# Routing's begin on ScalarE and in column groups, with hedgehog's reciprocal roots written in place

## The chip, the cores and the metric

The kernel runs on one core of one Trainium2 chip. The metric is the device time of one execution in microseconds (us). TensorE (PE, with its weight loads PEld), VectorE (DVE), ScalarE (ACT), GpSimd (POOL) and SyncE's DMA queue (SPq) each run a list of instructions in order and wait for each other through semaphores.

## The reference, cut to what matters

Four sublayers act on x of 8 batches x 512 tokens x 256 channels. Each adds to x the layer norm of what a branch makes of x. Three matter here: the third sublayer (linear attention, `hh` below), whose branch reads the normalised rows, and the fourth, a mixture of experts.

```python
x = x + _layernorm(_L1_attn_ref(_layernorm(x), ...))
x = x + _layernorm(_L1_ffn_ref(_layernorm(x), wg, w1, w3, w2))

def _L1_ffn_ref(x, wg, w1, w3, w2):
    xt = x.reshape(4096, 256)
    scores = softmax(xt @ wg, axis=-1)                 # 8 experts
    top_scores, sel = top_k(scores.T, 1024)            # 1024 tokens for each expert
    routed = xt[sel.reshape(-1)] * top_scores.reshape(-1, 1)
    ...
```

"Routing's begin" is all from the fourth sublayer's layer norm to the logits `xt @ wg`.

## The kernel before, in words

x stays in SBUF, 128 tokens on the partitions, as 8 batches of TT = 4 tiles of 128x256. Four stages follow each other: `gau` (to about 297 us of the trace), `mix` (to about 400), `hh` (to 738), `moe` (739 to 1167), then `close`. The first three share one program block; a barrier of all engines stands between them and `moe`. The order on each engine is written by hand.

**Norm.** `tile_stats` (L126) is one bn_stats for each tile, `whole_stats` (L131 to L142) seven small 128x4 operations on VectorE, four of them with both inputs in SBUF (three tensor_tensor, then a square). `root` (L148) raises the variance to -1/2 on GpSimd. `root_shift` adds `shift` = -mean x rstd (L154), so that ScalarE can normalise a tile with one activation (`scaled`, L158); `apply` (L171) does that on VectorE.

**hh.** `body(b)` handles tiles t = 0 to 3 of batch b; four engines are interleaved in it. Call tile (b, t) g = 4b + t. VectorE: `totals(g+1)` (L1316, L1319), `low_yT` (L1300), at t = 2 `hold_rstd` (L1254: copies `rstd` into `rs`, 128x4), `project(g+2)` (L1306 to L1312: reads `rs`, gives pmax and pmin), two masked scores (L1348), `divide`, at t = 0 `whole_stats` for batch b+1, at t = 1 `low_xT`, one `tile_stats` for batch b+2, `rest_tile` (at t = 1 with the whole statistics of the branch's output), and the state. GpSimd: `share` (L1100, 128x1024), `args` (L1091, L1094), at t = 0 `fetch` (L1112) and from b = 2 `rest_add` (L1106), at t = 1 the root for b+1, at t = 2 `root_shift` of the branch's norm, which ScalarE's `norm_o` waits for (L158). TensorE: transposes of the features, `project` and `values`, scores (L1441, L1446), `out`, L1512 and L1517 with the masked scores, then L1526.

The end of hh on VectorE is `low_yT(NG-2)`, `divide(NG-1)`, `low_yT(NG-1)`, and two `rest_tile`.

**moe, begin.** VectorE computes statistics and rows z of a batch (into `zbuf`), GpSimd the root, TensorE transposes z (`trans_z`, L2013, 8 transposes), ScalarE moves them to SBUF (L1743), TensorE makes the logits (`logit`, L2021): for each of 4 tiles 2 products with z as the stationary side (128x128) and `wg` as 8 moving columns. SyncE issues small loads, the first expert's weights (`load(0)`, 3 x 512 KB), and then for each batch the rows z and a block of zeros, 512 KB each, to DRAM. A `zbuf` half may be written again once its DMA has landed. When all logits are there, VectorE takes the maxima (L1833), and softmax and the search for the thresholds follow.

Of the kernel before, what the change touches and what calls it, by code (L numbers as in the profile page):

```python
# [17 lines left out]
ALU = mybir.AluOpType  # L18
# [638 lines left out]
def mix_layer(nc, s, w, space):  # L657
# [47 lines left out]
    def gpsimd(pool):  # L705
# [14 lines left out]
        s.norm.ahead_root(pool, s, 2)  # L720
# [290 lines left out]
def hedgehog_layer(nc, s, w, space):  # L1011
# [46 lines left out]
    fvar_ready, frstd_ready, rs_ready = sem("fvar_ready"), sem("frstd_ready"), sem("rs_ready")  # L1058
    rvar_ready, rrstd_ready, shift_ready = sem("rvar_ready"), sem("rrstd_ready"), sem("shift_ready")
    z_ready = sem("z_ready")  # L1060
    xT_done, xT_high, xT_low = sem("xT_done"), sem("xT_high"), sem("xT_low")
# [14 lines left out]
    out_program = HedgehogProgram()  # L1076

# [8 lines left out]
    def gpsimd(pool, mix_root, mix_done):  # L1086
# [31 lines left out]
        def body(b, first=False, second=False, last=False):  # L1118
            for t in range(TT):
# [33 lines left out]
        rest_add(B - 2)  # L1153
        root_shift(B - 1)
# [98 lines left out]
    def hold_rstd():  # L1253
        nc.vector.tensor_copy(rs[:, :], nm.rstd[:, :]).then_inc(rs_ready, 1)  # L1254

# [19 lines left out]
    def open_vector(dve):  # L1275
        dve.wait_ge(s.ahead_rstd, s.aheads)
        hold_rstd()
# [8 lines left out]
    def vector(dve, mix_stats, mix_rest):  # L1286
# [44 lines left out]
        def body(b, first=False, near=False, last=False):  # L1331
            for t in range(TT):
# [5 lines left out]
                if not (last and t >= TT - 2):  # L1338
                    if t == 2:
                        dve.wait_ge(v_ready, g + 2)  # L1340
                        dve.wait_ge(frstd_ready, b + 1)
                        hold_rstd()
# [34 lines left out]
        for t in range(TT):  # L1377
            front_tile(1, t)
        BODY = TT * 3 + 2 * Norm.STATS_STEPS
# [5 lines left out]
        divide(NG - 1)  # L1385
        low_yT(NG - 1)
# [165 lines left out]
    pr = out_program  # L1552
    pr.open_pool, pr.fill_pool, pr.gpsimd = open_pool, fill_pool, gpsimd
# [14 lines left out]
def moe(nc, s, w):  # L1568
# [6 lines left out]
    x, norms, bank, ident = s.x, (s.norm, s.norm2), s.bank, s.ident  # L1575
# [3 lines left out]
    with ExitStack() as ctx:  # L1579
# [14 lines left out]
        wg = sb("wg", [P, KC, NE])  # L1594
# [34 lines left out]
        var_ready, rstd_ready, z_ready = sem("var_ready"), sem("rstd_ready"), sem("z_ready")  # L1629
        zT_done, zT_ready, logits_done = sem("zT_done"), sem("zT_ready"), sem("logits_done")  # L1630
# [20 lines left out]
        rT_first = [bank[0], bank[1], bank[6], bank[7]]  # L1651
        b_list, b_order = bank[0][:, 0:W32], bank[0][:, W32:W32 + BLK]
# [12 lines left out]
        def _(sp):  # L1665
            sp.dma_start(wg[:, :, :], w["wg"].rearrange("(k p) n -> p k n", p=P)).then_inc(g_in, 16)
# [30 lines left out]
        def _(pool):  # L1697
            pool.memset(zeros[:, :, :], 0.0).then_inc(fill, 1)
            with pool.Fori(0, B // 2) as i:
                for par in range(2):  # L1700
                    pool.wait_ge(var_ready, 2 * i + par + 1)
                    norms[par].root(pool, rstd_ready)
# [34 lines left out]
        def _(act):  # L1737
            nc.scalar.preload_act_table(ACT.Exp)
            with act.Fori(0, B // 2) as i:
                for par in range(2):  # L1740
                    for k in range(KC):
                        act.wait_ge(zT_done, KC * (2 * i + par) + k + 1)
                        nc.scalar.activation(zbuf_t(par, k), bank[4 * par + k][:, :], ACT.Copy).then_inc(zT_ready, 1)  # L1743
# [60 lines left out]
        def _(dve):  # L1804
            steps = s.steps.on(dve)

            def stats(b, par):
                norms[par].stats(nc, steps, [tile_of(x, b, t) for t in range(TT)], var_ready)

            def norm(i, par):  # L1810
                b = 2 * i + par
                dve.wait_ge(rstd_ready, b + 1)
                dve.wait_ge(z_out[par], 16 * i)
                dve.wait_ge(zT_done, 2 * KC * i)
                for t in range(TT):
                    norms[par].apply(nc, zbuf(par, t), tile_of(x, b, t), t).then_inc(z_ready, 1)

            def norm_pair(i, last=False):

                stats(2 * i + 1, 1)  # L1820
                norm(i, 0)
                if not last:
                    stats(2 * i + 2, 0)
                norm(i, 1)

            stats(0, 0)
            steps.loop(0, B // 2 - 1, norm_pair, 2 * Norm.STATS_STEPS)
            norm_pair(B // 2 - 1, last=True)

            logits = bank[2][:, 0:GE].rearrange("p (g e) -> p g e", e=NE)  # L1830
            wide = [P, G_TILES, NE]
            dve.wait_ge(logits_done, B)
# [173 lines left out]
        def _(pe):  # L2006
            pe.wait_ge(g_in, 16)

            def trans_z(b, par):
                pe.wait_ge(z_ready, TT * b + TT)  # L2010
                for k in range(KC):
                    for t in range(TT):
                        last = nc.tensor.transpose(bank[4 * par + k][:, t * P:(t + 1) * P],  # L2013
                                                   zbuf(par, t)[:, k * P:(k + 1) * P], ident[:, :])
                    last.then_inc(zT_done, 1)

            def logit(b, par):
# [268 lines left out]
```

## Time and profile before

| | |
|---|---|
| median of 3 runs | 1209.4 us (1209.14 to 1209.53) |
| the profiled execution | 1210.68 us, span in the trace 1208.9 us |
| PE busy | 980.1 us (81%) |
| DVE busy | 865.8 us (72%) |
| ACT, POOL busy | 518.3 us (43%), 479.8 us (40%) |
| mean granted TensorE clock | 0.908 of 2.4 GHz |

Busy shares are means over stages with different limits, so the stages are read one by one below. "Granted clock" is 1.00 at 2.4 GHz and 0.50 at 1.2 GHz. Operations on one engine can overlap a little at their ends, so the distance from one start to the next is the better price of an operation in a row of them.

### The profile page before, as it was taken

The page shows a single profiled execution, that of the slowest core. Times are in us where ns is not written, and L with a number is a line of the kernel's source. Part 1 is how long each engine was busy: PE and PEld are TensorE (multiplying, and loading weights), DVE is VectorE, ACT ScalarE, POOL GpSimd, SP SyncE. Part 2 cuts the span into 40 slices and gives each one's busy share as a digit, 9 for nine tenths or more (in the row PEclk, how much of TensorE's full clock was granted, in tenths as well). Part 3 has the DMA queues.
Part 4 walks back from the last instruction along what each step waited for, and adds up shares of the span by engine and source line. Part 5 has one row for each costly group of instructions (what it writes and reads, how often), then busy time and mean ns, then how long its engine had stood idle before and what let it go on. Part 6 is the DMA issues. An engine that isn't in the chain of part 4 may idle for free. (4 is left out here: it accounts for less than half of the span.)

```text
span 1208.9 us, 23595 instructions
## 1 busy us (share of the span) xinstructions
PE 980.1 (81%) x8771; PEld 799.1 (66%) x8803; DVE 865.8 (72%) x2122; ACT 518.3 (43%) x938; POOL 479.8 (40%) x396
## 2 busy tenths in 40 slices
PE   5999999998898799989898883921499999999910
PEld 4666666776676677767677762920388888888810
DVE  5688888888987788988888864567557656555326
ACT  3333433434575455555555552210144444445314
POOL 1212222222344445555555542100536676665234
PEclk9999999999998899999999995555699999999965
DMA  8100000000000000000000003700334354453255
GB/s 274 37 1 0 0 0 0 0 1 1 1 0 0 1 2 2 2 1 0 0 0 0 0 2 105 236 4 0 124 79 106 69 118 111 110 108 54 26 118 191
DMA packets 51725, 56.97 MB, mean 47 GB/s; under 512 B 11347, under 2 KB 43604, under 8 KB 51668
## 3 DMA queue, kind: packets, MB, share of 16 engines
q1 hardware_dynamic: 37794, 37.97, 9.6%
q0 software_dynamic: 12288, 17.05, 8.4%
q10 hardware_dynamic: 1586, 1.19, 0.3%
q8 instruction: 37, 0.61, 0.2%
q14 instruction: 20, 0.16, 0.0%
HBM read 35.09 MB, written 21.10 MB: 46 GB/s over the span
## 5 line engine op out<-in xcount | busy, mean ns | idle before, releaser
L148 POOL TENSOR_TENSOR ln_rstd<-ln_var,ln_mhalf 128x4 f32<-128x4 f32 x72 | 78.1, 1086 | 304.4 <-DVE ln_var L142 304.4
L1720 POOL DMA_INDIRECT acc_dram<-moe_o,moe_mine x64 | 107.4, 1679 | 111.6 <-ACT moe_o L1766 94.5
L1972 DVE TENSOR_TENSOR moe_h<-bank,moe_gate 128x512 f32<-128x512 f32 x64 | 44.2, 691 | 99.5 <-PE bank L87 99.5
L1100 POOL TENSOR_TENSOR hh_feat<-hh_ex,hh_rtot 128x1024 f32<-128x1024 f32 x32 | 62.0, 1936 | 120.4 <-DVE hh_rtot L1319 120.4
L1711 POOL DMA_INDIRECT moe_got<-z_dram,moe_mine x64 | 71.2, 1112 | 96.8 <-DVE moe_mine L1937 77.6
L85 PE MATMUL bank<-moe_rh,moe_wl 128*128 128x512 f32 x256 | 101.9, 398 | 1.5 <-issue 1.5
L86 PE MATMUL bank<-moe_rl,moe_wh 128*128 128x512 f32 x256 | 100.3, 392 | 0.0
L87 PE MATMUL bank<-moe_rh,moe_wh 128*128 128x512 f32 x256 | 100.2, 392 | 0.0
L1776 ACT ACTIVATE moe_gate<-bank 128x512 f32<-128x512 f32 x64 | 38.3, 598 | 84.5 <-PE bank L87 84.5
L85 PE MATMUL bank<-moe_wh,moe_hl 128*128 128x256 f32 x256 | 72.9, 285 | 0.0
L87 PE MATMUL bank<-moe_wh,moe_hh 128*128 128x256 f32 x256 | 72.4, 283 | 0.0
L86 PE MATMUL bank<-moe_wl,moe_hh 128*128 128x256 f32 x256 | 72.4, 283 | 0.0
L85 PEld LDWEIGHTS bank<-moe_rh,moe_wl 128*128 128x128 f32 x256 | 48.4, 189 | 11.7 <-issue 1.8
L126 DVE BATCH_NORM_STATS2 ln_stats<-x 128x6 f32 (+1 forms) x128 | 46.4, 413 | 12.3 <-PEq L971 7.3
L87 PEld LDWEIGHTS bank<-moe_rh,moe_wh 128*128 128x128 f32 x256 | 48.3, 189 | 10.3
L86 PEld LDWEIGHTS bank<-moe_rl,moe_wh 128*128 128x128 f32 x256 | 48.5, 190 | 9.5
L1205 ACT ACTIVATE hh_att<-bank 128x512 f32<-128x512 f32 x64 | 34.8, 596 | 41.1 <-PE bank L1446 41.0
L86 PEld LDWEIGHTS bank<-moe_wl,moe_hh 128*128 128x128 f32 x256 | 49.1, 192 | 0.3
L85 PEld LDWEIGHTS bank<-moe_wh,moe_hl 128*128 128x128 f32 x256 | 49.0, 192 | 0.3
L87 PEld LDWEIGHTS bank<-moe_wh,moe_hh 128*128 128x128 f32 x256 | 49.0, 192 | 0.0
L1091 POOL TENSOR_TENSOR hh_ex<-hh_p,hh_pmax 128x512 f32<-128x512 f32 x32 | 34.8, 1087 | 32.8 <-DVE hh_pmax L1311 30.9
L1766 ACT ACTIVATE moe_o<-bank 128x512 f32<-128x512 f32 x32 | 19.1, 598 | 65.3 <-PE bank L87 65.3
(286 smaller groups left out, 3049.0 us busy)
## 6 DMA issues: line engine op xcount, KB each, us to landing
moe_raw<-in_w SPq DMA_DIRECT2D x24, 512.0 KB, 5.1
x<-in_x SPq DMA_DIRECT2D x8, 512.0 KB, 12.0
z_dram<-moe_o SPq DMA_DIRECT2D x8, 512.0 KB, 3.8
acc_dram<-moe_zeros SPq DMA_DIRECT2D x8, 512.0 KB, 4.6
cl_y<-acc_dram SPq DMA_DIRECT2D x8, 512.0 KB, 4.4
out<-cl_y SPq DMA_DIRECT2D x8, 512.0 KB, 3.0
moe_got<-z_dram,moe_mine POOLq DMA_INDIRECT x64, 2.8
acc_dram<-moe_o,moe_mine POOLq DMA_INDIRECT x64, 3.8
```

Of the source, the lines that this page charges most:

```text
L85: nc.tensor.matmul(out, sl, mh, start=first, stop=False)
L86: nc.tensor.matmul(out, sh, ml, start=False, stop=False)
L87: return nc.tensor.matmul(out, sh, mh, start=False, stop=last)
L126: steps.did(nc.vector.bn_stats(self.st[:, t, :], tile))
L148: pool.tensor_tensor(self.rstd[:, :], self.var[:, :], self.mhalf[:, :], ALU.pow).then_inc(rstd_ready, 1)
L1091: pool.tensor_tensor(ex[:, :, 0, :], p[:, :, :], pmax[:, :, :].to_broadcast([P, 2 * HEADS, HD]), ALU.subtract).then_inc(arg_ready, 1)
L1100: pool.tensor_tensor(feat[:, par, :].rearrange("p (h e) -> p h e", e=HD), ex[:, :, :, :].rearrange("p h s e -> p (h s) e"), rtot[:, :, :]. ...
L1205: nc.scalar.activation(att[:, r, :, :], b_sc[r][:, :].rearrange("p (c i) -> p c i", c=FC), ACT.Relu).then_inc(odd_ready, 1)
L1711: pool.indirect_dma_start(got[:, e % 2, j, :], None, s.z_dram, rows_of(e, j))\
L1720: pool.indirect_dma_start(s.acc_dram, rows_of(e, j), o[:, j, :], None, compute_op=ALU.add)\
L1776: nc.scalar.activation(gate[:, q % 2, :], bank[2 + q % 2][:, :], ACT.Silu).then_inc(gate_ready, 1)
L1972: nc.vector.tensor_tensor(h[:, q % 2, :], bank[4 + q % 2][:, :], gate[:, q % 2, :], ALU.mult)\
```

## The change

In hh: GpSimd writes the root straight into `rs` (`row_root`), after waiting until the projections and values of the old batch have been read; `hold_rstd` is gone with its waits on VectorE. `whole_stats` for batch b+2 stands at t = 3, after the fourth `tile_stats`, in place of `whole_stats` for b+1 at t = 0 of the next body; the one for batch 1 stands ahead of `body(0)`. At hh's end VectorE computes the statistics of batches 0 and 1 for moe between `divide(NG-1)` and `low_yT(NG-1)`, and GpSimd their roots and shifts.

In moe's begin: ScalarE normalises all rows (`scaled`); VectorE has only the statistics of batches 2 to 7; logits are made for two batches at once: four products (2 batches x 2 halves of the channels) with `wg`, padded by zeros to 32 columns, as the stationary side and 512 tokens moving, each into its own 32 partitions of one bank (`across`); one copy to SBUF (`move_both`); then four products with a constant 128x16 matrix `pairs`, which add the halves and turn the result back. One load (`pairs`) and a wait for the zeroed `wg` are new in front of SyncE's queue. Loops over pairs of batches are written out.

```diff
+    def row_root(pool, var_ready, at):
+        pool.wait_ge(var_ready, at)
+        pool.tensor_tensor(rs[:, :], nm.var[:, :], nm.mhalf[:, :], ALU.pow).then_inc(rs_ready, 1)
...
                 if t == 1 and not last:
-                    pool.wait_ge(fvar_ready, b + 1)
-                    pool.wait_ge(rs_ready, b + 1)
-                    nm.root(pool, frstd_ready)
+                    pool.wait_ge(p_ready, TT * b + TT)
+                    pool.wait_ge(v_ready, TT * b + TT)
+                    row_root(pool, fvar_ready, b + 1)
...
         rest_add(B - 2)
+        for n, norm in enumerate(s.moe_norms):
+            pool.wait_ge(next_var, n + 1)
+            norm.root_shift(pool, next_rstd, n + 1, next_shift)
         root_shift(B - 1)
...
                     if t == 2:
-                        dve.wait_ge(v_ready, g + 2)
-                        dve.wait_ge(frstd_ready, b + 1)
-                        hold_rstd()
                         dve.wait_ge(rs_ready, b + 2)
...
-                if t == 0 and not last:
-                    nm.whole_stats(nc, steps, fvar_ready)
...
                 if not (near or last):
                     front_tile(b + 2, t)
+                    if t == TT - 1:
+                        nm.whole_stats(nc, steps, fvar_ready)
...
         divide(NG - 1)
+        for n, norm in enumerate(s.moe_norms):
+            norm.stats(nc, steps, [tile_of(x, n, t) for t in range(TT)], next_var, minus=True)
         low_yT(NG - 1)
...
+            sp.wait_ge(wg_clear, 1)
+            sp.dma_start(wg[:, :, 0:NE], w["wg"].rearrange("(k p) n -> p k n", p=P)).then_inc(g_in, 16)
+            sp.dma_start(pairs[:, :], w["pairs"]).then_inc(g_in, 16)
...
+            pool.memset(wg[:, :, :], 0.0).then_inc(wg_clear, 1)
             pool.memset(zeros[:, :, :], 0.0).then_inc(fill, 1)
+            for b in range(2, B):
+                pool.wait_ge(var_ready, b - 1)
+                pool.wait_ge(z_ready, TT * (b - 1))
+                norms[b % 2].root_shift(pool, rstd_ready, b - 1, shift_ready)
...
+            def norm(b):
+                par = b % 2
+                if b >= 2:
+                    act.wait_ge(shift_ready, b - 1)
+                    act.wait_ge(z_out[par], 16 * (b // 2))
+                    act.wait_ge(zT_done, KC * (b - 1))
+                for t in range(TT):
+                    norms[par].scaled(nc, zbuf(par, t), tile_of(x, b, t), t).then_inc(z_ready, 1)
...
+            norm(0)
+            norm(1)
+            for i in range(B // 2):
+                move_zT(2 * i)
+                if 2 * i + 2 < B:
+                    norm(2 * i + 2)
+                move_zT(2 * i + 1)
+                if 2 * i + 3 < B:
+                    norm(2 * i + 3)
+                move_both(i)
...
+            def across(i):
+                pe.wait_ge(g_in, 32)
+                pe.wait_ge(zT_ready, 2 * KC * (i + 1))
+                if i >= 2:
+                    pe.wait_ge(both_ready, i - 1)
+                for par in range(2):
+                    for k in range(KC):
+                        q = KC * par + k
+                        last = nc.tensor.matmul(b_across[i % 2][q * W32:(q + 1) * W32, :], wg[:, k, :], zbuf_t(par, k),
+                                                start=True, stop=True)
+                last.then_inc(across_done, 1)
+            def logit(i):
+                pe.wait_ge(both_ready, i + 1)
+                rows = b_logits[:, 2 * TT * NE * i:2 * TT * NE * (i + 1)].rearrange("p (r t e) -> p r t e", r=2, t=TT)
+                for t in range(TT):
+                    last = nc.tensor.matmul(rows[:, :, t, :], both[:, t * P:(t + 1) * P],
+                                            pairs[:, :].rearrange("p (r e) -> p r e", r=2), start=True, stop=True)
+                last.then_inc(logits_done, 1)
+            trans_z(0)
+            trans_z(1)
+            for i in range(B // 2):
+                if i + 1 < B // 2:
+                    trans_z(2 * i + 2)
+                across(i)
+                if i + 1 < B // 2:
+                    trans_z(2 * i + 3)
+                logit(i)
```

## Rows read from the trace of the kernel before

**Rows 1.** Windows by body of hh: length, busy PE, PEld, DVE, ACT, POOL (instructions), clock.
```profile
530.26:570.92 40.66, 35.68 (x596) 29.34 (x592) 34.67 (x72) 21.98 (x42) 21.54 (x17) 0.96 0.00 0
...
652.37:691.05 38.68, 34.32 (x596) 28.45 (x592) 33.24 (x69) 21.96 (x42) 21.53 (x17) 1.00 0.00 0
451.44:489.53 38.09, 34.90 (x620) 28.98 (x614) 32.56 (x73) 21.79 (x42) 19.16 (x16) 1.00 0.01 2
416.58:451.44 34.86, 30.16 (x533) 25.02 (x539) 30.77 (x59) 18.45 (x33) 18.00 (x14) 0.95 0.01 2
```

**Rows 2.** Timeline of DVE: start, duration, engine, line, operation, [idle before].
```profile
553.15 1.84 DVE L1254 COPY hh_rs<-ln_rstd 128x4 f32<-128x4 f32 x1
555.22 0.75 DVE L1306 SCALAR_TENSOR_TENSOR hh_p<-bank,hh_rs,hh_bias_wide 128x512 f32<-128x512 f32 x1 [0.23 <-DVE hh_rs L1254]
...
570.92 1.22 DVE L1316 TENSOR_REDUCE hh_tot<-hh_ex 128x64 f32<-128x1024 f32 x1 [0.52 <-ACT hh_ex L1174]
...
578.14 0.32 DVE L131 TENSOR_TENSOR ln_dif<-ln_stats 128x4 f32<-128x4 f32 x1
...
578.46 2.35 DVE L133 TENSOR_TENSOR ln_cv<-ln_stats 128x4 f32<-128x4 f32 x1
...
581.46 0.43 DVE L126 BATCH_NORM_STATS2 ln_stats<-x 128x6 f32 x1
```

**Rows 3.** Timeline of POOL in the same stretch.
```profile
553.03 1.94 POOL L1100 TENSOR_TENSOR hh_feat<-hh_ex,hh_rtot 128x1024 f32<-128x1024 f32 x1 [4.35 <-DVE hh_rtot L1319]
556.77 1.06 POOL L1091 TENSOR_TENSOR hh_ex<-hh_p,hh_pmax 128x512 f32<-128x512 f32 x1 [1.80 <-DVE hh_pmax L1311]
...
568.09 1.07 POOL L1094 TENSOR_TENSOR hh_ex<-hh_pmin,hh_p 128x512 f32<-128x512 f32 x1
...
578.38 2.40 POOL L1106 TENSOR_TENSOR x<-x,hh_zn 128x1024 f32 x1
```

**Rows 4.** Waits from 440 to 720: waiter, releaser, us in total, times, longest.
```profile
PE bank L1512 <- DVE hh_att L1348: 15.7, 16, 2.2
...
PE bank L1441 <- DVE hh_yT_low L1300: 12.7, 6, 2.3
```

**Rows 5.** Timeline of hh's end.
```profile
728.79 0.42 DVE L1300 TENSOR_TENSOR hh_yT_low<-bank,hh_yT_high 128x256 fp32r<-128x256 f32 x1 [0.95 <-ACT hh_yT_high L1158]
...
733.68 2.08 ACT L158 ACTIVATE hh_zn<-hh_o,ln_shift,ln_rstd 128x256 f32<-128x256 f32 x4 [2.95 <-POOL ln_shift L154]
```

**Rows 6.** Timeline of moe's begin.
```profile
739.56 1.40 DVE L126 BATCH_NORM_STATS2 ln_stats<-x 128x6 f32<-128x256 f32 x4 [7.35 <-PEq L971]
...
742.08 1.41 DVE L126 BATCH_NORM_STATS2 ln_stats<-x 128x6 f32 x4
...
744.73 1.81 SPq L1676 DMA_DIRECT2D moe_raw<-in_w  x3
...
755.77 1.38 DVE L171 TENSOR_SCALAR moe_o<-x,ln_mean,ln_rstd 128x256 f32 x4 [3.41 <-DMA z_dram<-moe_o]
...
763.98 3.42 PE L2021 MATMUL bank<-moe_wg,moe_got 128*128 128x8 f32 x16
...
767.25 1.95 PE L2013 MATMUL bank<-ident,moe_o 128*128 128x128 f32 x8
...
768.38 0.60 ACT L1743 ACTIVATE moe_got<-bank 128x512 f32<-128x512 f32 x1 [3.56 <-PE bank L2013]
...
790.90 0.42 DVE L1833 TENSOR_REDUCE moe_top<-bank 128x32 f32<-128x256 f32 x1 [13.88 <-PE bank L2021]
```

**Rows 7.** Timeline of PE in hh: 32 products into four groups of 32 partitions.
```profile
577.52 1.08 PE L1517 MATMUL bank<-hh_att,hh_v 128*32 128x128 f32 x32 [0.18 <-DVE hh_att L1348]
```

**Rows 8.** Timeline of PE in mix: eight 512-column float32 products at the full clock.
```profile
386.15 3.60 PE L885 MATMUL bank<-mix_xkT,mix_wk 128*128 128x512 f32 x8
```

**Rows 9.** Window of hh's end, columns as in Rows 1.
```profile
731.00:734.00 3.00, 0.00 (x0) 0.00 (x0) 1.08 (x8) 0.32 (x1) 1.22 (x2) 0.50 0.00 0
```

**Rows 10.** The page's DMA issues: count, KB each, median us from issue to landing.
```profile
z_dram<-moe_o SPq DMA_DIRECT2D x8, 512.0 KB, 3.8
```

More of the change, by code:

```diff
@@ L719, in gpsimd @@
         s.hh.fill_pool(pool)
-        s.norm.ahead_root(pool, s, 2)
+        s.hh.row_root(pool, s.ahead_var, 2)
         body(B - 2, last=True)
@@ L1275, in open_vector @@
     def open_vector(dve):
-        dve.wait_ge(s.ahead_rstd, s.aheads)
-        hold_rstd()
         low_xT(dve, 0, b_xT)
@@ L1378, in vector @@
             front_tile(1, t)
+        nm.whole_stats(nc, steps, fvar_ready)
         BODY = TT * 3 + 2 * Norm.STATS_STEPS
@@ L1552, in hedgehog_layer @@
     pr = out_program
+    pr.row_root = row_root
     pr.open_pool, pr.fill_pool, pr.gpsimd = open_pool, fill_pool, gpsimd
@@ L1568, in moe @@
 def moe(nc, s, w):
-    x, norms, bank, ident = s.x, (s.norm, s.norm2), s.bank, s.ident
+    x, norms, bank, ident = s.x, s.moe_norms, s.bank, s.ident
     GE = G_TILES * NE
@@ L1592, in moe @@
         o = sb("o", [P, BLK, D])
-        wg = sb("wg", [P, KC, NE])
+        wg = sb("wg", [P, KC, W32])
+        pairs = sb("pairs", [P, 2 * NE])
+        both = sb("both", [P, T])
         ones, below = sb("ones", [P, P], BF16), sb("below", [P, P], BF16)
@@ L1738, in _, with move_zT, move_both @@
             nc.scalar.preload_act_table(ACT.Exp)
[L1739 to L1743, printed above, removed]
+            def norm(b):
[6 more added lines that the diff above has]
+                    norms[par].scaled(nc, zbuf(par, t), tile_of(x, b, t), t).then_inc(z_ready, 1)
+            def move_zT(b):
+                if b >= 2:
+                    act.wait_ge(across_done, b // 2)
+                for k in range(KC):
+                    act.wait_ge(zT_done, KC * b + k + 1)
+                    nc.scalar.activation(zbuf_t(b % 2, k), bank[4 * (b % 2) + k][:, :], ACT.Copy).then_inc(zT_ready, 1)
+            def move_both(i):
+                act.wait_ge(across_done, i + 1)
+                if i > 0:
+                    act.wait_ge(logits_done, i)
+                nc.scalar.activation(both[:, :], b_across[i % 2][:, :], ACT.Copy).then_inc(both_ready, 1)
+            norm(0)
[8 more added lines that the diff above has]
+                move_both(i)
             act.wait_ge(shifted, 1)
@@ L1805, in _ @@
             steps = s.steps.on(dve)
[L1807 to L1830, printed above, removed]
+            for b in range(2, B):
+                if b >= 4:
+                    dve.wait_ge(shift_ready, b - 3)
+                norms[b % 2].stats(nc, steps, [tile_of(x, b, t) for t in range(TT)], var_ready, minus=True)
+            logits = b_logits[:, 0:GE].rearrange("p (g e) -> p g e", e=NE)
             wide = [P, G_TILES, NE]
-            dve.wait_ge(logits_done, B)
+            dve.wait_ge(logits_done, B // 2)
             steps.did(nc.vector.tensor_reduce(top[:, :, 0], logits, AX.X, ALU.max))
@@ L2015, in trans_z @@
                     last.then_inc(zT_done, 1)
-            def logit(b, par):
-                pe.wait_ge(zT_ready, KC * b + KC)
+            def across(i):
[4 more added lines that the diff above has]
+                for par in range(2):
+                    for k in range(KC):
+                        q = KC * par + k
+                        last = nc.tensor.matmul(b_across[i % 2][q * W32:(q + 1) * W32, :], wg[:, k, :], zbuf_t(par, k),
+                                                start=True, stop=True)
+                last.then_inc(across_done, 1)
@@ L2019, in logit @@
+            def logit(i):
+                pe.wait_ge(both_ready, i + 1)
+                rows = b_logits[:, 2 * TT * NE * i:2 * TT * NE * (i + 1)].rearrange("p (r t e) -> p r t e", r=2, t=TT)
                 for t in range(TT):
-                    for k in range(KC):
-                        last = nc.tensor.matmul(bank[2][:, bass.ds((TT * b + t) * NE, NE)], zbuf_t(par, k)[:, t * P:(t + 1) * P],
-                                                wg[:, k, :], start=k == 0, stop=k == KC - 1)
+                    last = nc.tensor.matmul(rows[:, :, t, :], both[:, t * P:(t + 1) * P],
+                                            pairs[:, :].rearrange("p (r e) -> p r e", r=2), start=True, stop=True)
@@ L2023, in logit @@
                 last.then_inc(logits_done, 1)
-            def pair(i, last=False):
-                trans_z(2 * i + 1, 1)
-                logit(2 * i, 0)
-                if not last:
-                    trans_z(2 * i + 2, 0)
-                logit(2 * i + 1, 1)
-            trans_z(0, 0)
-            with pe.Fori(0, B // 2 - 1) as i:
-                pair(i)
-            pair(B // 2 - 1, last=True)
+            trans_z(0)
[7 more added lines that the diff above has]
+                logit(i)
@@ L2216, in build @@
                     ("carry_on", np.tile(np.arange(G_TILES) > 0, (P, NE))),
+                    ("pairs", np.kron(np.kron(np.eye(2), np.ones((KC, 1))), np.eye(W32)[:, :NE])),
                     ("unit", np.tile(4.0 ** np.arange(ROUNDS - 1, -1, -1), (P, 1)))):
@@ L2240, in build @@
         s.norm, s.norm2, s.norm3 = Norm(sb), Norm(sb, "_2"), Norm(sb, "_3")
+        s.moe_norms = (s.norm, s.norm3)
         s.bank = [ctx.enter_context(nc.psum_tensor(f"bank{i}", [P, 512], F32)) for i in range(8)]
```

27 lines of the change are left out of this document (12 added, 15 removed).

## The prediction

> **What bounds the kernel now.** I read the windows by body of hh first, then the timelines of VectorE, GpSimd and TensorE over one body, the waits of hh, and last the timelines of hh's end and of moe's begin.
>
> In hh a middle body takes 40.7 us (four of them, bodies 2 to 5), with PE busy 35.7 and DVE 34.7 [rows 1]. Neither is full; they wait for each other in turns. Two of DVE's tiny operations explain much. The copy of `rs`, 128x4 elements, lasts 1.84 us [rows 2]: it starts 0.12 us after GpSimd's 1.94 us L1100 and ends with it, at 554.99 against 554.97 [rows 3]. L133, also 128x4, lasts 2.35 us and ends at 580.81, when GpSimd's `rest_add` (578.38 + 2.40) ends [rows 2, 3]. So DVE stands still behind GpSimd twice in a body. PE then waits for masked scores and for `yT_low`, up to 2.2 and 2.3 us at a time [rows 4], and in bodies 2 to 5 its granted clock falls to half once (0.96 as a mean, PE busy 35.7 where body 6, with the same 596 products, has 34.3 at 1.00) [rows 1].
>
> The Trainium skill, page "SBUF — State Buffer", section "Who interferes with whom", says that a GpSimd operation and a VectorE copy in its two-port mode, or one with two SBUF inputs, exclude each other for the whole instruction. By that rule the durations above are locks, and the trace agrees. The same rule speaks against a part of the change: sums that are moved next to another GpSimd operation would be held there (second rival).
>
> In moe's begin the last logits are there at 790.90 [rows 6]. From about 757 PE sets the pace at 5.0 us a batch: 1.95 for the transposes, 3.42 for 16 products of 8 columns, less their overlap at the ends; it is at half clock. Before that, rows of batch 2 wait until 755.77 for the DMA of batch 0's rows, which is queued behind 1.5 MB of weights.
>
> **hh, the body.** Removed at t = 2: copy and wait, 553.15 to 555.22, 2.07 us, in seven bodies [rows 2]. Removed at t = 0: 578.14 to 581.46, 3.32 us, in bodies 2 to 6; in body 0 about 2.0 and in body 1 1.3, where no `rest_add` runs. Added at t = 3, bodies 0 to 5: the same sums without the hold, 739.56 to 742.08 less 1.40 for four bn_stats [rows 6], 1.1 us; half of it fills the 0.52 us in which DVE now waits ahead of L1316 [rows 2]. The one ahead of body 0 lies in DVE's idle time there, about 1.7 us: nothing. GpSimd's root costs the same; its new waits (projections and values of tile 3 read) are over when `args` of t = 1 ends, so nothing queued behind it (`share` of t = 2) is later.
>
> What is late next? I walk body 3's tile 2 through, keeping all durations. `project` starts at 553.2 instead of 555.2. GpSimd is busy with L1100 to 554.97, so `args` starts at 555.1 instead of 556.77 [rows 3]: 1.6 gained; root, shift, two `zn`, `o` and the exponentials on ACT follow it, and DVE's next `totals` starts 2.1 earlier. PE loses its 2.1 us wait for masked scores down to about 0.3, and I expect the clock dip, which follows that wait, to go: 2.6 us gained for PE at the end of tile 3. Tile 3 gives back some on DVE (1.1 - 0.5) but DVE is then about level with PE. Tile 0: PE starts 2.6 earlier, the masked scores too, and DVE drops 3.3, so tile 1's `totals` starts 5.5 earlier, `yT_low` is there in time, and PE's 2.3 us wait in tile 1 goes. At the end of tile 1 PE is 5.1 and DVE 5.0 us earlier: a body of 35.7. The floor is PE's busy time at full clock, 34.3 [rows 1], and a fraction of a us a tile for masked scores, about 35.2. As GpSimd-ACT chains at t = 2 become tight I take 36.1, a gain of 4.6 in each of bodies 2 to 5, 18.4. Body 6 has no dip and no sums to take over: 38.7 to 35.4, 3.3. Body 1: 38.1 to 35.6, 2.5. Body 0: 34.9 with fewer products, its 4.1 us of removed DVE work half covered, 1.9. Sum **-26.1**; ends -18 and -31 (all at 35.2).
>
> **hh's end.** Two batches' statistics are put in front of `low_yT(NG-1)`. One costs 742.08 - 739.56 = 2.52 [rows 6], two 5.05. They start where the 0.95 us of idle time ahead of `low_yT` begins, at 727.84 [rows 5]. `low_yT` starts at 732.9 instead of 728.79: +4.1. Everything behind it hangs on it in one chain (out, move, statistics, root, `zn`, `rest_add`, barrier), so all of it counts. The last six products now run after 5 us without PE work; at 731 to 734 the clock is at half [rows 9], which doubles their 0.7 us: +0.8. GpSimd's two roots run before `root_shift(B-1)` and are done, since DVE's last statistics come over 3 us behind them: nothing. **+4.9** (4.1 to 5.2).
>
> **moe's begin.** Start at the old times. SyncE waits for a memset and issues one load more (three take 1.81 [rows 6]): +0.7 on `load(0)` (744.73 to 745.4) and on the rows of batch 0, which land at about 756.3 instead of 755.7. So normalising batch 2 begins at 756.3; up to there nothing is gained, though ACT has the rows of batches 0 and 1 by 745. `move_zT(1)` and with it `across(0)` are queued behind `norm(2)` on ACT. From there ACT sets the pace. For two batches: two `norm` of four activations (2.08 for four with a start-to-start of 0.5 [rows 5]), 4.1; four moves and one more at 0.5 to 0.6 [rows 6], 2.7; 6.8 to 7.0 a pair. PE needs 2 x 1.95, for `across` one 512-column product (3.60 / 8 = 0.45 at full clock [rows 8], 0.9 at half) if the four groups run side by side, and 4/16 of 3.42 for `logit` [rows 6], together 5.8. That they run side by side is what L1517 shows: 32 products of 128 columns in 1.08 us [rows 7], where one after another at 0.45/4 they would take 3.6. DVE (2.5 a batch) and GpSimd's root (two tiny operations a batch) keep ahead. DMA: one batch is 1 MB; batch b's rows must land while ACT does b+1 and the moves; issue to landing is 3.8 us [rows 10] against 3.5 to 5: just covered. Batch 7's rows are ready at 775.1, its transposes at 777.2, moves 777.9, `across` 779.1, copy 779.8, `logit` 781.0, against 790.9: **-9.8** (-6 if DMA landings tell, -11 at best). Afterwards the work is the same as before.
>
> **Sum.** -26.1 + 4.9 - 9.8 = -31.0. From the span 1208.9 that is 1177.9; the median of runs stands 0.5 above the span (the profiled execution's own time 1.8), so 1209.4 - 31.0 = **1178.4**.
>
> **Rivals.**
> 1. As forecast, 1178.4: chance 0.62.
> 2. The body shrinks less. The clock dip stays (1.4 us of PE time a body [rows 1]) or the moved sums meet `args`: today L1094 ends at 569.16 [rows 3], 0.8 us ahead of where the sums would stand (570.92 less the 0.52 idle and one bn_stats of 0.43 [rows 2]); in my walk the margin is 0.45. A miss holds DVE by up to 1.06. By the page's lock rule that would happen as soon as DVE is 0.5 us further ahead of GpSimd than I have it. Body 38: 4 x 2.7 + 4 = 15 instead of 26: 1189. Chance 0.20.
> 3. The column groups of 512 columns run one after another: `across` 3.6 instead of 0.9, PE 8.4 a pair, and ACT and PE then take turns; the logits are ready at about 790.8 and moe's begin gains nothing: 1188. Against it is L1517. Chance 0.07.
> 4. Better: all bodies at PE's floor, 1172. Chance 0.06.
> 5. **Slower.** The array, with fewer pauses in hh, is granted half clock for much longer. One stretch at half clock costs 1.4 us of PE time a body [rows 1]; the 31 us are eaten by 22 more of them in 274 us, at a mean clock of about 0.85 in hh, and beyond that the kernel is slower, 1215 at 26. Against it: in body 6 and body 1 PE is as busy as it gets and has 1.00. Chance 0.02.
> 6. The edits don't do what they say: the copy and L133 are not held by GpSimd but stand for a wait that the trace hides, and the next operation inherits it; with the tail's +4.9 and moe's -9.8, 1204 to 1209. Chance 0.03.
>
> **Numbers.** A measurement of this kernel tells apart about 0.2%, 2.4 us. The range must hold cases 1, most of 2 and 3, and most of 4: 1171 to 1191. Faster 0.95, same 0.02, slower 0.03 (case 5 and a part of 6).
>
> **What would show it.** In the profile after: bodies of hh at 35.5 to 36.6 us with clock 1.00 and no operation of 128x4 on DVE above 0.4 us; waits of L1512 and L1441 mostly gone; `low_yT(NG-1)` 5 us behind `divide`, with the last products at half clock; ACT's first row of batch 2 some 17 us behind the block's begin; pairs of batches 7 us apart, ACT without gaps; `across` about 1 us; the maxima 41.5 us behind the block's begin instead of 51.4. Wrong would be: an `across` of 3 us or more, a DVE operation of 1 us at t = 3, or ACT waiting for z_dram at every batch.

## The result, and the profile after

The changed kernel takes 1175.8 us (median of four runs, 1175.4 to 1178.5), the kernel before, beside it on the same chip, 1209.5 us: a ratio of 0.9723, 95% interval 0.9706 to 0.9741. Forecast were 1178.4 with a range of 1171 to 1191. The profiled execution has a span of 1173.8 us against 1208.9, so 35.1 us are to be placed (the medians differ by 33.7; the profiled execution of before was at 1210.7, 1.2 above its median). Between fixed points of the two traces:

| stretch | before | after | difference | forecast |
|---|---|---|---|---|
| hh, bodies 0 to 6 (first `hh_tot` of each) | 274.5 | 246.6 | -27.9 | -26.1 |
| from body 7 to moe's first instruction | 48.5 | 52.8 | +4.3 | +4.9 |
| moe's begin, to the maxima (`moe_top`) | 51.4 | 40.5 | -10.9 | -9.8 |
| from the maxima to the end | 418.0 | 418.9 | +0.9 | 0 |
| up to body 0 | 416.6 | 415.0 | -1.6 | 0 |

The last line is no part of the change for the most part: in the profiled execution of before, `mix`'s L885 already starts 1.2 us later than after (386.15 against 384.99), and run c below, whose code is that of before up to there, reaches body 0 at 415.6 instead of 416.6. The line above it isn't told from nothing either: in the runs below that leave `moe` as before (a, b and c) the same stretch takes 417.8, 419.5 and 418.1 us.

**hh's bodies.** Windows of the kernel after, by the same rule as [rows 1]: body 0, body 3, body 6, and last moe's begin. Columns: length, busy PE, PEld, DVE, ACT, POOL, clock, DMA share, GB/s.

```profile
415.03:447.82 32.79, 29.65 (x558) 24.47 (x561) 27.46 (x58) 18.62 (x34) 18.00 (x14) 1.00 0.01 2
519.25:555.04 35.79, 34.30 (x590) 28.41 (x593) 30.63 (x72) 21.97 (x43) 21.52 (x17) 1.00 0.00 0
626.57:661.61 35.04, 33.90 (x588) 28.16 (x590) 28.59 (x61) 21.82 (x42) 21.53 (x17) 1.00 0.00 0
714.40:754.92 40.52, 21.04 (x128) 14.24 (x128) 13.60 (x66) 27.19 (x53) 7.66 (x14) 0.74 0.79 255
```

A middle body takes 35.8 us instead of 40.7 [rows 1]. DVE is busy 4.0 us less, which is what the copy and the held sums cost, and PE 1.4 less, because the stretch at half clock is gone: 1.00 in place of 0.96. PE's 34.3 is now 96% of the body. The waits, 440 to 690 us (waiter, releaser, us, times, longest):

```profile
PE bank L1516 <- DVE hh_att L1349: 3.0, 15, 0.2
PE bank L1439 <- ACT hh_o L1167: 3.0, 6, 0.6
PE bank L1445 <- DVE hh_yT_low L1304: 1.7, 1, 1.7
```

The two waits of [rows 4], 15.7 and 12.7 us there up to 720 and 15.3 and 11.0 up to 690, are down to 3.0 and 1.7. A new one, up to 0.6 us once a body, is for ACT's `hh_o` at t = 2. VectorE's timeline shows why the old ones are gone (L133 is the sum that was held, L1310 the first use of `rs`):

```profile
536.43 0.16 DVE L133 TENSOR_TENSOR ln_cv<-ln_stats 128x4 f32<-128x4 f32 x1
...
539.46 0.74 DVE L1310 SCALAR_TENSOR_TENSOR hh_p<-bank,hh_rs,hh_bias_wide 128x512 f32<-128x512 f32 x1
...
553.74 0.17 DVE L131 TENSOR_TENSOR ln_dif<-ln_stats 128x4 f32<-128x4 f32 x1
553.82 0.16 DVE L132 TENSOR_TENSOR ln_sum<-ln_stats 128x4 f32<-128x4 f32 x1
553.90 0.15 DVE L133 TENSOR_TENSOR ln_cv<-ln_stats 128x4 f32<-128x4 f32 x1
...
555.04 1.22 DVE L1320 TENSOR_REDUCE hh_tot<-hh_ex 128x64 f32<-128x1024 f32 x1
```

And GpSimd's, in the same body:

```profile
526.25 2.39 POOL L1112 TENSOR_TENSOR x<-x,hh_zn 128x1024 f32 x1
...
533.50 1.02 POOL L1082 TENSOR_TENSOR hh_rs<-ln_var,ln_mhalf 128x4 f32<-128x4 f32 x1
...
549.15 1.93 POOL L1106 TENSOR_TENSOR hh_feat<-hh_ex,hh_rtot 128x1024 f32<-128x1024 f32 x1 [4.32 <-DVE hh_rtot L1323]
551.24 1.06 POOL L1097 TENSOR_TENSOR hh_ex<-hh_p,hh_pmax 128x512 f32<-128x512 f32 x1 [0.17 <-POOL hh_feat L1106]
552.26 1.06 POOL L1100 TENSOR_TENSOR hh_ex<-hh_pmin,hh_p 128x512 f32<-128x512 f32 x1
```

The sum that took 2.35 us under `rest_add` [rows 2, 3] takes 0.15: at t = 3 the first of the three sums starts 0.42 us after GpSimd's last operation has ended (552.26 + 1.06). GpSimd itself is as busy as before, 21.5 us.

What PE's new wait for `hh_o` hangs on stands in the same body at t = 2 (GpSimd, then ScalarE, then PE):

```profile
542.52 1.06 POOL L1100 TENSOR_TENSOR hh_ex<-hh_pmin,hh_p 128x512 f32<-128x512 f32 x1
543.53 1.01 POOL L148 TENSOR_TENSOR ln_rstd<-ln_var,ln_mhalf 128x4 f32<-128x4 f32 x1
544.62 0.20 POOL L154 TENSOR_TENSOR ln_shift<-ln_mean,ln_rstd 128x4 f32<-128x4 f32 x1
```

```profile
544.92 1.09 ACT L158 ACTIVATE hh_zn<-hh_o,ln_shift,ln_rstd 128x256 f32<-128x256 f32 x2 [2.27 <-POOL ln_shift L154]
545.92 0.36 ACT L1167 ACTIVATE hh_o<-bank 128x256 f32<-128x256 f32 x1
```

```profile
546.42 1.06 PE L1439 MATMUL bank<-ident,hh_feat 128*128 128x128 f32 x8 [0.58 <-ACT hh_o L1167]
```

`hh_o` stands on ScalarE behind two `zn`, these waited 2.27 us for the shift, and the shift stands on GpSimd behind `args` and the root.

**hh's end and moe's begin.** VectorE first (batch 1's first statistics, then the last `yT_low`, then the maxima); SyncE's issues; ScalarE's rows of batches 2 and 4; PE.

```profile
700.68 1.40 DVE L126 BATCH_NORM_STATS2 ln_stats<-x 128x6 f32<-128x256 f32 x4
...
703.02 0.42 DVE L1304 TENSOR_TENSOR hh_yT_low<-bank,hh_yT_high 128x256 fp32r<-128x256 f32 x1
...
754.92 0.42 DVE L1856 TENSOR_REDUCE moe_top<-bank 128x32 f32<-128x256 f32 x1 [16.12 <-PE bank L2058]
```

```profile
720.36 1.46 SPq L1688 DMA_DIRECT2D moe_raw<-in_w  x3
722.23 0.41 SPq L1697 DMA_DIRECT2D z_dram<-moe_o  x1
```

```profile
729.89 2.07 ACT L158 ACTIVATE moe_o<-x,ln_shift,ln_rstd 128x256 f32<-128x256 f32 x4 [9.19 <-issue]
...
735.92 0.60 ACT L1773 ACTIVATE moe_both<-bank 128x512 f32<-128x512 f32 x1 [1.03 <-PE bank L2049]
...
737.37 2.07 ACT L158 ACTIVATE moe_o<-x,ln_shift,ln_rstd 128x256 f32<-128x256 f32 x4
```

```profile
733.92 1.94 PE L2049 MATMUL bank<-moe_got,moe_wg 128*32 128x512 f32 x8
735.78 1.09 PE L2036 MATMUL bank<-ident,moe_o 128*128 128x128 f32 x8
736.71 0.96 PE L2058 MATMUL bank<-moe_pairs,moe_both 128*128 128x16 f32 x8
...
747.67 1.06 PE L2049 MATMUL bank<-moe_got,moe_wg 128*32 128x512 f32 x8
```

The eight recorded instructions of `across` take 1.06 us at the full clock (1.94 at half), where eight recorded 512-column instructions one after another took 3.60 [rows 8]: the column groups run side by side. The trace records each of these float32 products as two instructions: the four products of `across` as eight, the four 512-column products of `mix`'s L885 as eight, the eight products of the old `logit` as sixteen. ScalarE's pairs start 7.5 and 7.2 us apart. Before them it does nothing for 9.2 us, while the rows of batch 0 are on their way behind the weights of the first expert.

### The profile page after: what moved, and what is told of

It reads as the page before. It is cut to its first block and busy times, and to the rows that moved or that the text cites. A ratio compares the mean times of both kernels' runs of the same rounds, so it can differ in the third digit from the quotient of the medians.

```text
span 1173.8 us, 23343 instructions
## 1 busy us (share of the span) xinstructions
PE 953.1 (81%) x8707; PEld 767.7 (65%) x8739; DVE 830.2 (71%) x2082; ACT 534.5 (46%) x974; POOL 480.7 (41%) x405
## 5 line engine op out<-in xcount | busy, mean ns | idle before, releaser
L148 POOL TENSOR_TENSOR ln_rstd<-ln_var,ln_mhalf 128x4 f32<-128x4 f32 x64 | 69.0, 1078 | 297.5 <-DVE ln_var L142 276.2
L1817 ACT ACTIVATE moe_gate<-bank 128x512 f32<-128x512 f32 x64 | 38.3, 598 | 84.9 <-PE bank L87 84.9
L126 DVE BATCH_NORM_STATS2 ln_stats<-x 128x6 f32<-128x256 f32 (+1 forms) x128 | 46.4, 412 | 22.1 <-POOL ln_shift L154 9.9
L87 PEld LDWEIGHTS bank<-moe_rh,moe_wh 128*128 128x128 f32 x256 | 48.5, 189 | 10.3
L86 PEld LDWEIGHTS bank<-moe_rl,moe_wh 128*128 128x128 f32 x256 | 48.5, 190 | 9.5
L1349 DVE TENSOR_TENSOR hh_att<-bank,hh_causal 128x512 f32<-128x512 f32 x64 | 41.2, 686 | 8.5 <-PE bank L1450 7.8
```

The costliest lines, as they stand in the source:

```text
L86: nc.tensor.matmul(out, sh, ml, start=False, stop=False)
L87: return nc.tensor.matmul(out, sh, mh, start=False, stop=last)
L126: steps.did(nc.vector.bn_stats(self.st[:, t, :], tile))
L148: pool.tensor_tensor(self.rstd[:, :], self.var[:, :], self.mhalf[:, :], ALU.pow).then_inc(rstd_ready, 1)
L1349: nc.vector.tensor_tensor(att[:, r, :, :], b_sc[r][:, :].rearrange("p (c i) -> p c i", c=FC), causal[:, :, :].to_broadcast([P, FC, P]), AL ...
L1817: nc.scalar.activation(gate[:, q % 2, :], bank[2 + q % 2][:, :], ACT.Silu).then_inc(gate_ready, 1)
```

## The experiments

Each time is a median of at least four runs; "before" was measured beside each group (1209.1 to 1210.0). Ratios are to it.

**1 and 2. Each half of hh's change alone, on the kernel before.** The root in place:

```diff
-                    pool.wait_ge(rs_ready, b + 1)
-                    nm.root(pool, frstd_ready)
+                    pool.wait_ge(p_ready, TT * b + TT)
+                    pool.wait_ge(v_ready, TT * b + TT)
+                    row_root(pool, fvar_ready, b + 1)
...
-                        hold_rstd()
```

> The kernel before with the root in place alone: no copy of the scales on VectorE, the sums still at t=0. The theory of two separate stops: the wait of PE for VectorE at t=2 (the copy of 1.84 us under GpSimd's work) goes, the one at t=0 (ln_cv held 2.35 us) stays, so a full body goes from 40.7 to about 38.5 and the kernel to 1209.4 - 7 x 2.0 = about 1195. Rival, one stop at a time sets the body (the other is slack once PE lags): nearly nothing, above 1204. Rival, either stop alone starts the half clock, so only both together bring the gain: also above 1204.

The sums moved:

```diff
-                if t == 0 and not last:
-                    nm.whole_stats(nc, steps, fvar_ready)
...
                     front_tile(b + 2, t)
+                    if t == TT - 1:
+                        nm.whole_stats(nc, steps, fvar_ready)
```

> The kernel before with the sums of the statistics moved to t=3 alone; the copy of the scales stays at t=2. The theory of two separate stops: the hold of 2.35 us at t=0 and PE's wait for yT_low go, a full body goes to about 38.0, the kernel to 1209.4 - 7 x 2.2 = about 1194 (a_root and b_sums together some 28). Rival of a stop that moves: at t=3 the sums meet GpSimd's other work and a 128x4 operation of them takes over 1.5 us there; then above 1204.

Measured: the root alone 1192.9 us (0.9865, 0.9842 to 0.9889), the sums alone 1196.3 (0.9883, 0.9867 to 0.9900). The waits of PE from 440 to 690 us, first with the root in place, then with the sums moved:

```profile
PE bank L1438 <- DVE hh_yT_low L1300: 11.0, 5, 2.3
...
PE bank L1509 <- DVE hh_att L1345: 2.8, 14, 0.2
```

```profile
PE bank L1513 <- DVE hh_att L1348: 15.3, 14, 2.2
```

Each edit takes away its own wait and leaves the other as it was; with the sums moved, the wait for `yT_low` is not in the list at all. The two stops are separate, and both rivals (that one alone sets the body, or that the half clock needs both gone) fall. But the sizes overlap. Window of a middle body and of the one after it, root in place:

```profile
559.72:597.71 37.99, 34.30 (x596) 28.45 (x592) 32.74 (x71) 21.97 (x42) 21.55 (x17) 1.00 0.00 0
597.71:637.19 39.48, 35.87 (x596) 29.96 (x592) 32.77 (x72) 21.99 (x42) 21.54 (x17) 0.96 0.00 0
```

A body falls from 40.7 to 38.0 with the root alone and to 37.35 with the sums alone: 2.7 and 3.35, together 6.0, where both give 4.9. Both halves count the end of the same half-clock stretch, worth 1.5 us (the two rows above: 39.48 against 37.99, PE busy 35.87 against 34.30), which has gone from most bodies with either edit; that fits the 1.1 us by which the halves sum to more than the whole. Over bodies 0 to 6 the traces give 15.1 and 14.2 us, against 27.9 for both.

**3. What holds the sum at t = 0.** GpSimd's wide add moved, VectorE's program untouched, on the kernel before:

```diff
-                if t == 0 and not (first or second):
-                    rest_add(b - 2)
                 if t == 1 and not last:
...
                     nm.root(pool, frstd_ready)
+                if t == 1 and not (first or second):
+                    rest_add(b - 2)
```

> The kernel before with GpSimd's add of 1024 columns moved from the start of t=0 to t=1, behind the root. It tests what holds ln_cv at t=0. If it is GpSimd's wide add beside it, ln_cv falls to 0.16 us at t=0 and another operation of VectorE at t=1 takes over 1.5 us; time 1200 to 1210, for the hold only moves. If the hold is VectorE's own (its place in the tile, its operands), ln_cv stays at 2.3 us and the time stays within 3 us of 1209.4.

Measured: 1203.1 us (0.9952, 0.9927 to 0.9977). VectorE at t = 0 and at t = 1, then GpSimd's add:

```profile
572.33 0.32 DVE L131 TENSOR_TENSOR ln_dif<-ln_stats 128x4 f32<-128x4 f32 x1
572.58 0.15 DVE L132 TENSOR_TENSOR ln_sum<-ln_stats 128x4 f32<-128x4 f32 x1
572.65 0.15 DVE L133 TENSOR_TENSOR ln_cv<-ln_stats 128x4 f32<-128x4 f32 x1
...
582.64 1.09 DVE L131 TENSOR_TENSOR ln_dif<-ln_stats 128x4 f32<-128x4 f32 x1
```

```profile
581.31 2.39 POOL L1106 TENSOR_TENSOR x<-x,hh_zn 128x1024 f32 x1
```

L133 at t = 0 falls from 2.35 to 0.15 though nothing of it changed, and the next sum of two SBUF tiles that falls under the add, `ln_dif` of the other norm, lasts from 582.64 to 583.73; the add ends at 583.70. So the hold belongs to GpSimd's operation and lasts to its end; it is 1.1 instead of 2.35 because the sum arrives later in it. Not every VectorE operation is held: a bn_stats that starts at 581.86, inside the add, takes 0.42 as it does elsewhere, and the `hh_xT_low` before it, with one PSUM input, 1.29 for two with the add under way as without. The expectation of over 1.5 us at t = 1 missed. The time fell by 6.7 us, since 1.1 of hold is less than 2.35 and PE's wait for `yT_low` went down with it, from 11.0 to 3.9 us; and three of the four middle bodies (38.3 us) have the clock at 1.00 throughout, where all four had the half-clock stretch before.

This run tests the hold of the sum. For the copy of `rs` no run moves GpSimd's operation, but the kernel before has it both ways: seven copies start just after L1100 and end within 0.03 us of it (1.84 to 1.91 us), and the eighth, ahead of hh, with GpSimd idle since 392.64, takes 0.16:

```profile
394.94 0.16 DVE L1254 COPY hh_rs<-ln_rstd 128x4 f32<-128x4 f32 x1
```

**4. moe's begin and hh's tail alone** (hh's bodies as before, in the changed kernel).

```diff
-                    row_root(pool, fvar_ready, b + 1)
+                    nm.root(pool, frstd_ready)
...
+                        hold_rstd()
...
+                if t == 0 and not last:
+                    nm.whole_stats(nc, steps, fvar_ready)
```

> The changed kernel with hh's bodies as they were (root beside, copy, sums at t=0): only routing's begin and the first statistics in hh's tail are new. Theory (parts add up): hh's bodies lose their 27.9, so 1175.8 + 28 = about 1203.5; the block's maxima 40.5 us after its begin as in the changed kernel, hh's end 4.3 longer than before. Rival, the gain of the beginning needs hh's: above 1207; rival, hh's gain was partly that of the new tail: below 1199.

Measured: 1205.1 us (0.9956, 0.9940 to 0.9973). The middle bodies are back at 40.7, hh's end takes 52.8 us and moe's begin 41.7. To the changed kernel the bodies are worth 29.3 us, and what is left to tail and begin together is 1205.1 against 1209.9: -4.8. The parts add up within 2 us. But this begin is the changed kernel's, instruction for instruction, and takes 41.7 us where that took 40.5, with a mean clock of 0.66 where that had 0.74:

```profile
741.81:783.53 41.72, 23.68 (x128) 16.18 (x128) 13.59 (x66) 27.21 (x53) 7.66 (x14) 0.66 0.77 247
```

The old begin varies as well: 51.4 before, 50.1, 49.9 and 51.4 in a, b and c. So differences of about 1.5 us between two begins, each read from one execution, aren't told from nothing.

**5. What in moe's begin gains.** First (run e) the logits as before (eight products of 8 columns a batch, sixteen recorded instructions, no groups and no copy of them), everything else as in the changed kernel:

```diff
-                        last = nc.tensor.matmul(b_across[i % 2][q * W32:(q + 1) * W32, :], wg[:, k, :], zbuf_t(par, k),
-                                                start=True, stop=True)
+                        last = nc.tensor.matmul(b_logits[:, (TT * b + t) * NE:(TT * b + t + 1) * NE],
+                                                zbuf_t(b % 2, k)[:, t * P:(t + 1) * P],
+                                                wg[:, k, 0:NE], start=k == 0, stop=k == KC - 1)
```

> The changed kernel with the logits as before: for each batch eight products of 8 columns with the rows stationary, no column groups, no copy of `both`; norms stay on ScalarE. Theory (the forecast's): ScalarE sets the begin at about 7 us a pair, the old products' cost on TensorE is hidden there but for the last batch; since the copy of 0.6 us a pair goes too, the time is 1174 to 1178. Rival: TensorE with its half clock sets the pace once the small products return; then 1180 or more, and the column groups carry part of the gain.

Measured: 1187.8 us (0.9819, 0.9802 to 0.9837), 12 us slower than the changed kernel: my theory fell, the rival holds. Window of its begin, up to the maxima, and two groups of PE in it:

```profile
715.40:767.00 51.60, 40.81 (x192) 40.22 (x192) 13.59 (x66) 26.18 (x49) 7.69 (x14) 0.50 0.62 200
```

```profile
743.37 1.95 PE L2029 MATMUL bank<-ident,moe_o 128*128 128x128 f32 x8
745.11 3.42 PE L2038 MATMUL bank<-moe_wg,moe_got 128*128 128x8 f32 x16
748.39 1.95 PE L2029 MATMUL bank<-ident,moe_o 128*128 128x128 f32 x8
```

The begin takes 51.6 us, as before the change (51.4), at half clock throughout and with PE at 5.0 us a batch. With ScalarE at 3.5 us a batch I should have seen that 5.0 is larger; my own prediction had the number. With the groups PE is busy 21.0 us instead of 40.8. Of what the begin gains, 11 us are theirs (10, taken from run f's begin), and the first statistics and ScalarE's normalising give nothing without them.

Second, the rows normalised on VectorE again, the groups kept:

```diff
-                    norms[par].scaled(nc, zbuf(par, t), tile_of(x, b, t), t).then_inc(z_ready, 1)
+                    norms[par].apply(nc, zbuf(par, t), tile_of(x, b, t), t).then_inc(z_ready, 1)
```

> The changed kernel with the rows normalised on VectorE again (as before: tensor_scalar per tile), the column groups and the statistics in hh's tail kept. Theory: VectorE then has 2.6 us of statistics and 1.3 of rows a batch (3.66 measured from one batch to the next in the kernel before) against ScalarE's 3.55, so a pair takes some 7.3 to 8, and the engine that normalises is hardly what the change gained by: 1175 to 1180. Rival: ScalarE's normalising carries the gain of the begin, since VectorE then waits for GpSimd's root in every batch; then 1182 or more.

Measured: 1177.8 us (0.9730, 0.9707 to 0.9752). The begin takes 41.4 us instead of 40.5, which is less than f's 41.7. The profiled run is 4.5 us longer than the changed kernel's: 0.8 in the begin, 1.5 by a stretch of half clock in hh's body 0 (34.3 instead of 32.8 us), 0.8 ahead of body 0 and 1.2 behind the maxima. That stretch in body 0 stands in this run and in those of 7 and 8 below, and not in those of the changed kernel, d, e and h. The medians differ by 2.0 us and the intervals overlap: moving the normalising to ScalarE is not shown to be worth anything.

**6. The first statistics in hh's tail.** Once back in moe's begin (run h):

```diff
-        for n, norm in enumerate(s.moe_norms):
-            norm.stats(nc, steps, [tile_of(x, n, t) for t in range(TT)], next_var, minus=True)
...
-            for b in range(2, B):
+            for b in range(B):
```

> The changed kernel with the first statistics of routing back at the begin of routing (batches 0 and 1, with their roots), out of hh's tail. Theory: there they cost 4.3 us of path, while in routing's begin they hide behind SyncE's ten issues of constants (batch 0's rows leave SyncE 7.8 us after the block's begin, and would be ready after some 6): the way from body 7's first hh_tot to the block returns to about 48.5 from 52.8, the maxima stay about 40.5 to 41.5 after the begin, the kernel comes to 1171.5 to 1173. Rival (the purpose of the move): the begin grows by the 2.5 us of a batch's statistics and the 1.3 of root and shift; then 1175 to 1177.

And for d:

```diff
         divide(NG - 1)
-        for n, norm in enumerate(s.moe_norms):
-            norm.stats(nc, steps, [tile_of(x, n, t) for t in range(TT)], next_var, minus=True)
+        first.whole_stats(nc, steps, next_var, minus=True)
         low_yT(NG - 1)
         rest_tile(NG - 2, TT - 2)
+        for t in range(TT - 1):
+            second.tile_stats(nc, steps, tile_of(x, 1, t), t)
         rest_tile(NG - 1, TT - 1)
```

> The changed kernel with routing's first statistics spread in hh's tail instead of standing in one piece ahead of the last yT_low: batch 0's four tiles before the last division, its sums after it, batch 1's tiles only behind hh's last own ones. The forecast's step that these statistics cost hh's end some 4 us of path is tested: if they stand on the path, the way from body 7's first hh_tot to the block's first instruction falls from 52.8 us to 49 to 50.5 and the kernel to 1172 to 1174. Rival: the end is set by the last output product and its rest anyway; then 1175 to 1176.5.

Measured: 1173.9 us (0.9697, 0.9678 to 0.9716) for h and 1173.2 (0.9701, 0.9682 to 0.9719) for d, against 0.9723 of the changed kernel; the intervals overlap, so the profile has to tell. The expectation of h, 1171.5 to 1173, missed by 0.9. In h, hh's end falls from 52.8 to 49.5 us and the begin grows from 40.5 to 41.9; in d they are 49.4 and 41.2. In h the begin shows who hides the statistics (ScalarE, then SyncE):

```profile
715.58 2.07 ACT L158 ACTIVATE moe_o<-x,ln_shift,ln_rstd 128x256 f32<-128x256 f32 x4 [2.60 <-POOL ln_shift L154]
```

```profile
719.43 0.41 SPq L1692 DMA_DIRECT2D z_dram<-moe_o  x1
```

Batch 0's rows are finished at 717.65, and SyncE, busy with constants and weights, sends them at 719.43. As the change places them, the statistics cost 3.3 us of path in the tail (hh's end takes 52.8 us in all five runs that keep them there, f, e, i, g and the changed kernel). What they save in the begin is 1.4 us or less: f's begin, with the statistics in the tail, takes 41.7 too.

**7. The 9.2 us of ScalarE.** `load(0)` behind the rows of batch 7 (run g):

```diff
-            load(0)
             sp.wait_ge(fill, 1)
...
+            load(0)
             sp.wait_ge(score_ready, 1)
```

> The changed kernel with SyncE's load of the first expert's weights (three DMAs) moved from ahead of the rows of batch 0 to behind those of batch 7. Theory: ScalarE's 9.2 us without work in routing's begin are the rows of batch 0 queued behind these weights; they shrink to about 4, norm(2) starts about 10 us after the block's begin instead of 15.5, the maxima at about 35.5 instead of 40.5, the kernel at about 1171. Rival: ScalarE waits for the statistics' shift or for the transposes, not for the rows; then 1175 to 1176.5. Rival: the weights come so late that the first expert waits for them; then 1180 or more.

Measured: 1172.3 us (0.9691, 0.9674 to 0.9709). ScalarE's rows of batch 2, and its first use of the weights:

```profile
725.94 2.07 ACT L158 ACTIVATE moe_o<-x,ln_shift,ln_rstd 128x256 f32<-128x256 f32 x4 [3.17 <-issue]
...
755.86 3.23 ACT L1790 ACTIVATE moe_wh<-moe_raw 128x512 fp32r<-128x512 f32 x6 [2.19 <-DMA moe_raw<-in_w]
```

The 9.2 us shrank to 3.2, batch 2 starts 9.5 us after the begin instead of 15.5, and the begin takes 35.9 us. That first use of the weights now waits 2.2 us for them. Of the 4.7 us, 3.5 arrive in the median. After the maxima it takes 419.9 against 418.9 us, which is no more than runs with an unchanged `moe` differ by; in this profiled run body 0 has its half-clock stretch.

**8. d and g together**, with the ten constants behind the rows as well:

```diff
-            for dst, src in ((ones[:, :], w["ones"]), ...
-                sp.dma_start(dst, src).then_inc(c_in, 16)
...
+            for dst, src in ((ones[:, :], w["ones"]), ...
+                sp.dma_start(dst, src).then_inc(c_in, 16)
+            load(0)
             sp.wait_ge(score_ready, 1)
```

> d_tail and g_weights together, and SyncE's ten small loads of constants also behind the rows of batch 7. The sum of the theories: 1175.8 - 2.5 - 5 - up to 2 for the constants' issues (batch 0's rows leave SyncE about 4 us earlier, of which the engines use a part) = 1165 to 1168. Rival: the first row needs its first transfer's whole landing either way and ScalarE's 7.1 us a pair are filled up later by the transfers of rows; then 1170 to 1172.

Measured: 1167.0 us (0.9647, 0.9629 to 0.9664), the fastest of all and faster than the changed kernel, whose interval it doesn't touch. ScalarE at its rows of batch 2, and the window of the begin:

```profile
719.19 2.08 ACT L158 ACTIVATE moe_o<-x,ln_shift,ln_rstd 128x256 f32<-128x256 f32 x4 [0.37 <-issue]
```

```profile
712.60:747.00 34.40, 24.19 (x128) 16.16 (x128) 13.62 (x67) 27.12 (x53) 7.58 (x14) 0.65 0.77 250
```

Counted from the begin, the rows of batch 2 start 2.8 us sooner than in g, but the maxima only 1.4: ScalarE, 27.1 us busy in 34.4, then waits elsewhere for transfers and PE. So the brake that the rival named is there and takes half of what was won, but the time is the theory's (1165 to 1168) and not the rival's.

## Why the prediction came out right, step by step

- **hh's bodies, -26.1 forecast, -27.9 measured.** The mechanism is shown: two separate stops (1, 2), each GpSimd's hold on a VectorE operation (for the sum by 3, for the copy by the ends of the operations and the one free copy), and a half-clock stretch that goes with them. My walk gave 35.7 and the bodies are 35.7 to 35.8; the 0.4 us that I added for "chains at t = 2" was wrong, and is most of the miss (4 x 0.35). The chain itself is there as named, `args`, root, shift, two `zn`, `o`, and PE waits up to 0.6 us for its end once a body, but the body is the walk's 35.7 with that wait in it.
- **The moved sums and `args` (second rival).** The margin forecast was 0.45 us, the trace has 0.42, and no 128x4 operation at t = 3 lasts over 0.17. The Trainium skill, page "SBUF — State Buffer", section "Who interferes with whom", says that a VectorE operation with two inputs in SBUF contends with a GpSimd one that reads SBUF, and that one with at most one such input, outside the two-port modes, does not. [Rows 2, 3] and experiment 3 agree: L133 and `ln_dif` were held (2.35 and 1.09 us), `hh_xT_low` (1.29 for two) and bn_stats (0.42) were not. The rival didn't come, but it stands 0.4 us away.
- **hh's end, +4.9 forecast, +4.3 measured.** The term held: 3.7 up to the last `yT_low`, where I had 4.1, and 0.7 behind it, where I had 0.8. That it buys almost nothing was not in my working. I priced the statistics in the tail and never asked what they would cost where they had been. Experiment 6 has it: 1.4 us or less.
- **moe's begin, -9.8 forecast (790.9 less 781.0 is 9.9), -10.9 measured.** From the rows of batch 2 to the maxima I had 24.7 us and it took 25.0. The miss is the point at which these rows start: 15.5 us after the begin instead of 16.8, since batch 0's rows landed 7.7 us after their issue and not 8.8 as before. "ACT without gaps" was wrong by a wait of 0.7 to 1.2 us for `across` in three of four pairs. The term for `across` was mis-sized by half: I divided 3.60 by eight recorded instructions and took the quotient, 0.45, for a product, but a product is two of them, 0.90 at the full clock. So `across` is 0.9 at full and 1.8 at half clock by [rows 8], not 0.45 and 0.9; measured were 1.06 and 1.94. PE's sum for a pair at half clock, 5.8, was too small by about 0.9 with it. The other error went the other way: the clock did not stay at half, its mean is 0.74, and `across` took 1.94, 1.62, 1.06 and 1.06 in the four pairs. That the two cancel is luck: in run f, the same begin with a mean clock of 0.66, the way from the rows of batch 2 to the maxima is 26.7 us. There the rows started 15.0 us after the begin.
- **The column groups (third rival).** They run side by side. Groups one after another were priced at 1188, and no run has them; by the point above that price, with 3.6 for `across` at half clock, was too low, since eight recorded instructions take 3.60 at the full clock. Run e, without groups, comes to 1187.8 by another sum: PE at 5 us a batch gives the old begin back.
- **After the maxima** 0.9 us came back that I had at nothing. Run b, with `moe` untouched, has 1.5 there, so it is not shown that the change did it.
- The slower case needed a lower clock in hh; it is 1.00 in bodies 0 to 6.

## What to carry to other kernels

A tiny VectorE operation that lasts microseconds is a reading of another engine: compare its end with the end of GpSimd's operation, and move either of the two; the gain is the part of the hold for which TensorE waited, and the half-clock stretch that goes with the wait (1.5 us here), but two such repairs share the last. In a short stage ask first which engine's time per batch is largest (here PE's 5.0 us of transposes and small products at half clock), since relieving any other gives nothing. And when a stage's first transfer gates it, what is needed later belongs behind it in its queue: 4.7 us of the begin here, for one call moved.

## What the hardware did that I had not expected

The granted clock in moe's begin depends on the products. In the five kernels with the small ones (before, a, b, c, e) its mean is 0.50, with PE busy 40.8 us of 50 to 52; in the seven with the groups it is 0.62 to 0.74, with PE busy 21.0 to 24.2 us of 34 to 42. In the changed kernel it changes between its two levels: `across` takes 1.94 us at 733.92 and 1.06 at 747.67. Why the level differs among these seven is not shown: f has the changed kernel's begin and 0.66 where that has 0.74, so the 0.64 and 0.65 of g and of the last version say nothing of their own order. And of GpSimd's hold: it takes only some of VectorE's operations, so a bn_stats can run inside the very add that stops a sum of 128x4.
